# An attention and mixture-of-experts block on one Trainium2 core: ScalarE's exponential taken two query tiles ahead, in the step in which its maximum is made

## The chip, the core and the metric

The kernel runs on one core of a Trainium2 chip. The metric is the device time of one execution in microseconds (us). The core has five engines that run side by side and meet through semaphores: TensorE (PE in the profile, its weight loads PEld), VectorE (DVE), ScalarE (ACT), GpSimd (POOL) and SyncE (SP), whose queue starts the DMA transfers. Each engine works through its own instructions in program order.

## What is computed

One transformer block over x of 2 x 1024 tokens of width 256: a modulated layer norm, causal attention with 16 heads of 128, and a layer of 8 experts of rank 128 with the top 2 chosen for each token. The attention is the part that matters here:

```python
h = _layernorm(x, axis=-1) * (1 + ca) + sa
q = jnp.einsum('bpd,hde->bphe', h, W_Q) + b_Q      # k and v alike
scores = jnp.einsum('bqhe,bkhe->bhqk', q, k) / ATTN_SCALE
scores = jnp.where(causal, scores, IGNORE)
attn = jax.nn.softmax(scores, axis=-1)
z = jnp.einsum('bkhe,bhqk->bqhe', v, attn)
x = x + ga * (jnp.einsum('bqhe,hed->bqd', z, W_O) + b_O)
```

All products are made in near float32 precision: each operand is split into a high and a low part (hi and lo), and a product is three matmuls, hi x hi, lo x hi and hi x lo.

## The kernel before

The 16 heads are worked off in 8 pairs (`pair(i, ...)`; pairs 1 to 6 are a loop on each engine). A pair has 4 units u (2 batches x 2 heads), and a unit has 8 steps q, one for each tile of 128 queries; tile q has (q + 1) x 128 key columns. So a pair has 32 steps. `schedule` yields the steps, and `AHEAD` is 2. In step t, counted through all units, each engine issues:

- TensorE: `score` of tile t+2 into one of two PSUM tiles (`s_tile`), after the exponential of tile t has read it; then the step's pieces.
- VectorE: `maximum` of tile t+2 (L1091 mask and maximum of the diagonal block, L1094 maximum of the rest, L1098 `neg_max`), `invert` of tile t+1 (L1104, the inverse of the exponentials' sum, `inv_sum`), the lo copies of the step's pieces (L1122 `q_lo`, `k_lo`; L1145 `z_lo`), and `half_lo` of tile t (L1137, the low half of the probabilities, in fp16).
- ScalarE: `exponential` of tile t+1 (L987, it reads `s_tile` and `neg_max`, and writes `probs` and their sum), then the hi copies of the step's pieces (L996 `q_hi`, `k_hi`; L1012 `z_hi`; L1001 values; L1017 out projection).
- GpSimd: `half_hi` of tile t+1 (L685, and L687 `inv_scaled`), splits of weights at the start of units, and additions.
- SyncE: the two DMA transposes of tile t's halves into `pT`, which TensorE needs for z.

The pieces of a step are matmul groups beside the scores, set by hand in tables:

```python
PIECES_EVEN = [(0, "wo", 0), (1, "wo", 1), (2, "proj", 0), (3, "proj", 1), (4, "z", 1), (5, "z", 0),
               (6, "wo", 2), (6, "proj", 2), (7, "proj", 3), (7, "wo", 3)]
```

The odd units have `v` where the even ones have `wo`; ScalarE and VectorE take z one step later than TensorE makes it, in steps 5 and 6. A first unit with transposes of h (`h1`) and a last unit with the second norm (`h2`) have tables of their own. A hi copy on ScalarE reads the piece's PSUM bank; the lo copy on VectorE reads the bank and the hi copy. It is the lo copy (or for `v` and `wo` ScalarE's copy) that makes the bank free for the next piece but one.

`probs`, `halves`, `neg_max` and the sums have 4 slots each, by q modulo 4. The exponential of a tile waits for its maximum and for `half_lo` of the tile four before.

Of the kernel before, what the change touches and what calls it, by code (L numbers as in the profile page):

```python
# [69 lines left out]
def pieces_of(first, last, u):  # L70
    if last and u == UNITS - 1:
        return numbered(PIECES_END)
    if first and u == 0:
        return numbered(PIECES_START)
    return numbered(PIECES[u % 2])


def wait(eng, sem, value):

    if isinstance(value, int) and value <= 0:  # L80
        return
    eng.wait_ge(sem, value)
# [388 lines left out]
def attend(nc, sb, sem, g):  # L471
# [10 lines left out]
    AHEAD, SLOTS = 2, 4  # L482
    with ExitStack() as scope:
# [44 lines left out]
        def tiles_to(i, u, q):  # L528
            return UNITS * QT * i + QT * u + q + 1
# [20 lines left out]
        def after(i, u, q, n):  # L550

            t = QT * u + q + n
            return i + t // (UNITS * QT), t // QT % UNITS, t % QT
# [7 lines left out]
        def target(i, u, what, k):  # L561

            if what == "z":
                return (i, u) if k == 0 else before_unit(i, u)
            if what == "proj":
                return next_unit(i, u)
            if what == "v":
                return (i, 1) if u == 1 else (i + 1, 0)
            if what in ("h1", "h2", "router"):
                return (0, 0)  # L570
            return {0: (i - 1, 1), 2: (i, 0), 3: (i, 1)}[u]
# [6 lines left out]
        def bank_free(eng, i, u, n, first, last):  # L578

            def same(pieces):  # L580
                return [(what, k) for m, (_, what, k) in pieces if m is not None and m % 2 == n % 2]

            here = same([(m, x) for m, x in pieces_of(first, last, u) if m is not None and m < n])
            if here:
                bi, bu, (what, k) = i, u, here[-1]
            elif first and u == 0:
                wait(eng, LEFT["v"], v_to(0, 0, 2 + n % 2))
                return
            else:
                bi, bu = before_unit(i, u)  # L590
                what, k = same(pieces_of(first and bu == u - 1, False, bu))[-1]
            wait(eng, LEFT[what], COUNT[what](*target(bi, bu, what, k), k))

        def schedule(first, last, late=True):


            for u in range(UNITS):
                for q in range(QT):
                    pieces = [(n, what, k) for n, (at, what, k) in pieces_of(first, last, u) if at + (late and what == "z") == q]
                    left = QT * (UNITS - u) - q - 1 if last else QT  # L600
                    yield u, q, pieces, left >= AHEAD, left >= 1

        def bank_of(n, k):
            return z_bank[k] if n is None else p_bank[n % 2]
# [20 lines left out]
        with nc.Block() as block:  # L625
# [52 lines left out]
            def _(pool):  # L678
# [46 lines left out]

                def pair(i, first, last):
                    for u, q, _, _, more in schedule(first, last):
                        if (u, q) == (1, 0):

# [249 lines left out]
            def _(act):  # L979
                act_spare = (S["mask_ready"], [act.alloc_register(f"act_until_{n}") for n in range(2)])  # L980
                def exponential(i, u, q):
                    s = q % SLOTS
                    w = (q + 1) * P
                    wait(act, S["max_ready"], tiles_to(i, u, q))
                    bi, bu, bq = after(i, u, q, -SLOTS)
                    wait(act, S["half_lo"], tiles_to(bi, bu, bq))
                    nc.scalar.activation(probs[s][:, 0:w], s_tiles[q % 2][:, 0:w], ACT.Exp, bias=neg_max[:, s:s + 1],  # L987
                                         scale=SCALE, accum_out=row_sum[:, s:s + 1]).then_inc(S["exp_done"], 1)
# [10 lines left out]
                def take_values(bank, i, b, k):  # L999
                    wait_apart(act, act_spare, (S["v_psum"], v_to(i, b, k)), (S["v_lo"], v_to(i, b, k) - 2))  # L1000
                    nc.scalar.activation(v_out[k % 2], bank[:, :], ACT.Copy, scale=v_scale[:, bass.ds(i, 1)]).then_inc(S["v_out"], 1)  # L1001

                def square_values(i):
                    wait_apart(act, act_spare, (S["raw_qkv_in"], 16 * (i + 1)), (S["norm_psum"], i))
                    nc.scalar.activation(squares[:, :, :].rearrange("p c n -> p (c n)"), raw_qkv[:, 2, :],
                                         ACT.Square).then_inc(S["wv_squares"], 1)
# [32 lines left out]
                TAKE = {"proj": hi_projection, "v": take_values, "z": hi_z, "h1": hi_h1, "h2": hi_h2, "wo": take_projected}  # L1039

                def pair(i, first, last):
                    for u, q, pieces, _, more in schedule(first, last):
                        if more:
                            exponential(*after(i, u, q, 1))
                        if first and (u, q) == (1, 0):
                            act.wait_ge(S["h1_lo"], NORM1_BANKS - EARLY)
                        if last and (u, q) == FIRST_UP_AT:
                            act.wait_ge(g["wa_in"], 16)
                            nc.scalar.activation(w_a_first[0], raw[:, 0:FIRST * KC * RANK], ACT.Copy).then_inc(S["first_up_hi"], 1)
                        if last and (u, q) in SQUARE_AT:  # L1050

                            n = SQUARE_AT.index((u, q))
                            act.wait_ge(S["h2_full"], KC * (n + 1))
                            act.wait_ge(S["res_ready"], 4)
                            nc.scalar.activation(square[n], full[n], ACT.Square).then_inc(S["squared"], 1)
                        for n, what, k in pieces:
                            if what in TAKE and not (what == "wo" and last and u == UNITS - 1):
                                TAKE[what](bank_of(n, k), *target(i, u, what, k), k)
                        if not last and (u, q) == (2, 1):
                            square_values(i)  # L1060
# [3 lines left out]
                    hi_h1(z_bank[k], 0, 0, EARLY + k)  # L1064
                for k in range(2):
                    take_values(p_bank[k % 2], 0, 0, k)
                exponential(0, 0, 0)
                for k in range(2, 4):
                    hi_projection(p_bank[k % 2], 0, 0, k)
                for k in range(2, 4):  # L1070
                    take_values(p_bank[k % 2], 0, 0, k)
                pair(0, True, False)
                with act.Fori(1, PAIRS - 1) as i:
                    pair(i, False, False)
                pair(PAIRS - 1, False, True)
                act.wait_ge(S["ex_first"], 1)
                nc.scalar.activation(choice["ex"], choice["ex"], ACT.Exp)
# [3 lines left out]
            def _(dve):  # L1081
# [37 lines left out]
                def lo_projection(bank, i, u, k):  # L1119
                    kind, _, dst = proj_target(u, k)  # L1120
                    wait(dve, S["proj_hi"], proj_to(i, u, k))
                    v.scalar_tensor_tensor(out=dst[1][:, :], in0=bank[:, :], scalar=bias_of(kind, i, u % 2),  # L1122
                                           in1=dst[0][:, :].bitcast(F32), op0=ALU.add, op1=ALU.subtract).then_inc(S["proj_lo"], 1)
# [604 lines left out]
```

## Time and profile before

| | before |
|---|---|
| median of 3 runs | 1035.39 us (1034.97 to 1035.54) |
| the profiled execution | 1034.97 us, span 1033.2 us |
| PE busy | 936.6 us, 91% of the span |
| DVE busy | 809.6 us, 78% |
| POOL busy | 658.8 us, 64% |
| ACT busy | 481.6 us, 47% |
| SP's transposes | 512, 2.6 us from issue to landing (median) |

Busy time is the time in which an engine had an instruction under way. The span is that of the profile; the execution's time has a little around it. The attention lies between 36 and about 884 us, ahead of it are norms and modulation, behind it the experts. The granted clock of TensorE is given as a share of full speed.

### The profile page before, as it was taken

The page shows a single profiled execution, that of the slowest core. Times are in us where ns is not written, and L with a number is a line of the kernel's source. Part 1 is how long each engine was busy: PE and PEld are TensorE (multiplying, and loading weights), DVE is VectorE, ACT ScalarE, POOL GpSimd, SP SyncE. Part 2 cuts the span into 40 slices and gives each one's busy share as a digit, 9 for nine tenths or more (in the row PEclk, how much of TensorE's full clock was granted, in tenths as well). Part 3 has the DMA queues.
Part 4 walks back from the last instruction along what each step waited for, and adds up shares of the span by engine and source line. Part 5 has one row for each costly group of instructions (what it writes and reads, how often), then busy time and mean ns, then how long its engine had stood idle before and what let it go on. Part 6 is the DMA issues. An engine that isn't in the chain of part 4 may idle for free. (4 is left out here: it accounts for less than half of the span.)

```text
span 1033.2 us, 20161 instructions
## 1 busy us (share of the span) xinstructions
PE 936.6 (91%) x5441; PEld 739.0 (72%) x5441; DVE 809.6 (78%) x2114; ACT 481.6 (47%) x953; POOL 658.8 (64%) x851
## 2 busy tenths in 40 slices
PE   5889898989999999999999999999999995888997
PEld 5677676767777677777777777777777674667886
DVE  7588786887788778877887788778879978677666
ACT  2465454544554455445554454445544443233432
POOL 2468675766676767676767676767676776244534
PEclk9899999999999999999999999999999997798999
DMA  5255455555544454445544554455445572420001
GB/s 174 58 89 96 89 132 89 95 91 97 127 93 90 91 129 96 89 87 128 101 84 87 128 101 85 89 128 99 87 86 102 133 134 55 77 72 1 22 21 41
DMA packets 322102, 94.80 MB, mean 92 GB/s; under 512 B 312433, under 2 KB 318705, under 8 KB 321905
## 3 DMA queue, kind: packets, MB, share of 16 engines
q1 hardware_dynamic: 322032, 94.08, 44.1%
q14 instruction: 51, 0.41, 0.1%
q8 instruction: 19, 0.31, 0.1%
HBM read 16.42 MB, written 2.10 MB: 18 GB/s over the span
## 5 line engine op out<-in xcount | busy, mean ns | idle before, releaser
L685 POOL TENSOR_SCALAR halves<-probs,inv_sum 128x128 f16<-128x128 f32 (+7 forms) x256 | 222.8, 870 | 256.2 <-issue 171.4
L1137 DVE SCALAR_TENSOR_TENSOR halves<-probs,inv_scaled,halves 128x128 f16<-128x128 f32 (+7 forms) x256 | 264.5, 1033 | 45.3 <-POOL inv_scaled L687 45.0
L987 ACT ACTIVATE probs<-s_tile,neg_max 128x128 f32<-128x128 f32 (+7 forms) x256 | 188.9, 738 | 200.1 <-DVE neg_max L1098 199.3
L1094 DVE TENSOR_REDUCE m_rest<-s_tile 128x1 f32<-128x128 f32 (+6 forms) x224 | 153.1, 684 | 0.0
L814 PE MATMUL s_tile<-k_hi,q_hi 128*128 128x512 f32 (+3 forms) x384 | 139.5, 363 | 13.7 <-ACT probs L987 13.2
L814 PE MATMUL z_bank<-pT,v_hi 128*128 128x512 f16 (+3 forms) x384 | 127.2, 331 | 23.1 <-DMA pT<-halves 22.0
L815 PE MATMUL s_tile<-k_lo,q_hi 128*128 128x512 f32 (+3 forms) x384 | 134.2, 349 | 0.0
L816 PE MATMUL s_tile<-k_hi,q_lo 128*128 128x512 f32 (+3 forms) x384 | 133.5, 348 | 0.0
L815 PE MATMUL z_bank<-pT,v_hi 128*128 128x512 f16 (+3 forms) x384 | 126.7, 330 | 0.0
L816 PE MATMUL z_bank<-pT,v_lo 128*128 128x512 f16 (+3 forms) x384 | 123.3, 330 | 0.0
L814 PE MATMUL p_bank<-h_hi,w_qkv_hi 128*128 128x512 f32 x256 | 104.2, 407 | 15.0 <-POOL w_qkv_lo L718 10.0
L1091 DVE CUSTOM_DVE_ANT_0 s_tile<-s_tile,mask 128x128 f32<-128x128 f32 x256 | 74.6, 291 | 53.9 <-PE s_tile L816 52.5
L815 PE MATMUL p_bank<-h_lo,w_qkv_hi 128*128 128x512 f32 x256 | 101.5, 397 | 0.0
L816 PE MATMUL p_bank<-h_hi,w_qkv_lo 128*128 128x512 f32 x256 | 100.9, 394 | 0.0
L814 PEld LDWEIGHTS s_tile<-k_hi,q_hi 128*128 128x128 f32 x384 | 73.6, 192 | 31.5 <-ACT probs L987 21.8
L695 POOL TENSOR_TENSOR acc<-acc,projected 128x512 f32<-128x512 f32 x60 | 92.8, 1546 | 0.0
L814 PEld LDWEIGHTS z_bank<-pT,v_hi 128*128 128x128 f16 x384 | 37.8, 98 | 67.5 <-issue 40.4
L814 PE MATMUL p_bank<-w_o_hi,z_hi 128*128 128x256 f32 x256 | 77.5, 303 | 9.1 <-DVE z_lo L1145 4.7
L687 POOL TENSOR_SCALAR inv_scaled<-inv_sum 128x1 f32<-128x1 f32 x256 | 84.9, 332 | 0.0
L703 POOL TENSOR_TENSOR v_lo<-x_first,v_hi 128x512 f16<-128x512 f32 x64 | 78.1, 1220 | 5.5
L815 PEld LDWEIGHTS s_tile<-k_lo,q_hi 128*128 128x128 f32 x384 | 73.9, 193 | 8.5
L816 PEld LDWEIGHTS s_tile<-k_hi,q_lo 128*128 128x128 f32 x384 | 73.4, 191 | 8.5
(228 smaller groups left out, 2264.2 us busy)
## 6 DMA issues: line engine op xcount, KB each, us to landing
pT<-halves SPq DMA_TRANSPOSE x512, 2.6
raw<-in_wqkv SPq DMA_DIRECT2D x7, 768.0 KB, 4.9
raw<-in_wo SPq DMA_DIRECT2D x8, 256.0 KB, 2.9
out<-acc SPq DMA_DIRECT2D x3, 512.0 KB, 3.0
acc<-in_x SPq DMA_DIRECT2D x2, 512.0 KB, 4.9
wm<-in_wmod SPq DMA_DIRECT2D x1, 1024.0 KB, 9.0
acc<-in_x SPq DMA_DIRECT2D x1, 1024.0 KB, 11.2
raw<-in_wa SPq DMA_DIRECT2D x1, 1024.0 KB, 5.3
```

Of the source, the lines that this page charges most:

```text
L685: pool.tensor_scalar(halves[s][:, 0, 0:q + 1, :], probs[s][:, 0:(q + 1) * P].rearrange("p (k n) -> p k n", n=P), inv_sum[:, s:s + 1], P_SC ...
L687: pool.tensor_scalar(inv_scaled[:, s:s + 1], inv_sum[:, s:s + 1], P_SCALE, None, ALU.mult).then_inc(S["inv_scaled"], 1)
L695: pool.tensor_tensor(dst, dst, projected[k % 2][:, :], ALU.add).then_inc(S["wo_added"], 1)
L703: pool.tensor_tensor(lo, v_out[k % 2], hi, ALU.subtract).then_inc(S["v_lo"], 1)
L814: mm(dst, a[0], b[0], start=start, stop=False)
L815: mm(dst, a[0], b[1], start=False, stop=False)
L816: return mm(dst, a[1], b[0], start=False, stop=stop)
L987: nc.scalar.activation(probs[s][:, 0:w], s_tiles[q % 2][:, 0:w], ACT.Exp, bias=neg_max[:, s:s + 1], scale=SCALE, accum_out=row_sum[:, s:s ...
L1091: v.tensor_tensor_reduce(out=diag, in0=diag, in1=mask[:, :], scale=1.0, scalar=-3e38, op0=ALU.add, op1=ALU.max, accum_out=m_diag[:, s:s + ...
L1094: v.tensor_reduce(out=m_rest[:, s:s + 1], in_=t[:, 0:q * P], axis=AX.X, op=ALU.max).then_inc(S["partial_max"], 1)
L1137: v.scalar_tensor_tensor(out=halves[s][:, 1, 0:q + 1, :], in0=probs[s][:, 0:(q + 1) * P].rearrange("p (k n) -> p k n", n=P), scalar=inv_sc ...
```

## The change

ScalarE's steps take another tile: in step t the exponential of tile t+2, so far that of tile t+1. Ahead of the first step the exponentials of the first two tiles are made, so far of one. Nothing else is edited; VectorE, TensorE, GpSimd and SyncE keep their instructions and their order.

```diff
                 def pair(i, first, last):
-                    for u, q, pieces, _, more in schedule(first, last):
-                        if more:
-                            exponential(*after(i, u, q, 1))
+                    for u, q, pieces, ahead, _ in schedule(first, last):
+                        if ahead:
+                            exponential(*after(i, u, q, AHEAD))
...
                 for k in range(2):
                     take_values(p_bank[k % 2], 0, 0, k)
-                exponential(0, 0, 0)
+                for q in range(AHEAD):
+                    exponential(0, 0, q)
                 for k in range(2, 4):
                     hi_projection(p_bank[k % 2], 0, 0, k)
```

On ScalarE, before, steps 2 to 6 of an even unit (the third of a pair) stand like this; the step begins with its exponential, and the last number is the width in columns:

```order
L987 ACTIVATE probs,row_sum<-s_tile,neg_max 128x512 [waits half_lo,max_ready]
L996 ACTIVATE q_hi<-p_bank,biases 128x512 [waits scores,proj_psum]
L987 ACTIVATE probs,row_sum<-s_tile,neg_max 128x640 [waits half_lo,max_ready]
L996 ACTIVATE k_1_hi<-p_bank,biases 128x512 [waits scores,proj_psum]
L987 ACTIVATE probs,row_sum<-s_tile,neg_max 128x768 [waits half_lo,max_ready]
L987 ACTIVATE probs,row_sum<-s_tile,neg_max 128x896 [waits half_lo,max_ready]
L1012 ACTIVATE z_hi<-z_bank,biases 128x512 [waits z_psum]
L987 ACTIVATE probs,row_sum<-s_tile,neg_max 128x1024 [waits half_lo,max_ready]
L1012 ACTIVATE z_hi<-z_bank,biases 128x512 [waits wo_psum,z_psum]
L1017 ACTIVATE projected<-p_bank,v_back 128x512 [waits wo_added,wo_psum]
L996 ACTIVATE k_hi<-p_bank,biases 128x512 [waits scores,proj_psum]
```

In the changed kernel the same five steps on ScalarE are:

```order
L987 ACTIVATE probs,row_sum<-s_tile,neg_max 128x640 [waits half_lo,max_ready]
L996 ACTIVATE q_hi<-p_bank,biases 128x512 [waits scores,proj_psum]
L987 ACTIVATE probs,row_sum<-s_tile,neg_max 128x768 [waits half_lo,max_ready]
L996 ACTIVATE k_1_hi<-p_bank,biases 128x512 [waits scores,proj_psum]
L987 ACTIVATE probs,row_sum<-s_tile,neg_max 128x896 [waits half_lo,max_ready]
L987 ACTIVATE probs,row_sum<-s_tile,neg_max 128x1024 [waits half_lo,max_ready]
L1012 ACTIVATE z_hi<-z_bank,biases 128x512 [waits z_psum]
L987 ACTIVATE probs,row_sum<-s_tile,neg_max 128x128 [waits half_lo,max_ready]
L1012 ACTIVATE z_hi<-z_bank,biases 128x512 [waits wo_psum,z_psum]
L1017 ACTIVATE projected<-p_bank,v_back 128x512 [waits wo_added,wo_psum]
L996 ACTIVATE k_hi<-p_bank,biases 128x512 [waits scores,proj_psum]
```

Each exponential has moved ahead of the hi copies of one step: the one of 640 columns stood between q_hi and k_1_hi and stands ahead of q_hi now.

On VectorE, step 3 of the same unit stands as before (the row with m_rest, L1094 of before, belongs to the maximum of the tile of 768 columns):

```order
L1091 ISA s_tile,m_diag<-s_tile,mask 128x128
L1091 ISA m_diag 128x1
L1094 TENSOR_REDUCE m_rest<-s_tile 128x1
L1098 TENSOR_SCALAR neg_max<-m_diag,m_rest 128x1
L1104 RECIPROCAL inv_sum<-row_sum 128x1
L1122 SCALAR_TENSOR_TENSOR k_1_lo<-p_bank,biases,k_1_hi 128x512
L1137 SCALAR_TENSOR_TENSOR halves<-probs,inv_scaled,halves 128x512
```

Nothing moved here: k_1_lo reads k_1_hi, which on ScalarE stood behind the exponential of the tile of 640 columns and now stands behind that of 768 columns, whose neg_max is the fourth row of this step.

## Rows read from the trace of the kernel before

**Rows 1.** Windows by head pair: length, busy time by engine, granted clock, DMA, GB/s.

```profile
36.00:142.00 106.00, 96.07 (x541) 74.90 (x540) 87.06 (x234) 55.65 (x111) 73.14 (x98) 0.97 0.44 81
142.00:249.50 107.50, 99.71 (x578) 76.41 (x578) 85.03 (x218) 51.73 (x105) 72.12 (x96) 0.98 0.52 99
249.50:353.90 104.40, 98.73 (x579) 76.27 (x578) 83.68 (x218) 52.13 (x106) 72.44 (x96) 1.00 0.49 100
...
667.20:771.50 104.30, 98.65 (x580) 76.25 (x579) 83.66 (x218) 52.09 (x107) 72.63 (x97) 1.00 0.50 101
771.50:884.00 112.50, 95.02 (x546) 73.02 (x545) 97.46 (x260) 51.40 (x104) 75.56 (x104) 0.94 0.52 105
```

**Rows 2.** Waits of VectorE, 458.35 to 562.76 us: total, times, longest.

```profile
DVE s_tile L1091 <- PE s_tile L816: 7.0, 5, 2.1
DVE halves L1137 <- POOL inv_scaled L687: 6.3, 3, 3.3
DVE k_lo L1122 <- ACT k_hi L996: 4.6, 4, 1.8
DVE q_lo L1122 <- ACT q_hi L996: 1.1, 1, 1.1
```

**Rows 3.** Waits for exponentials in front of scores, whole run.

```profile
PEld s_tile L814 <- ACT probs L987: 21.8, 27, 3.4
PE s_tile L814 <- ACT probs L987: 13.2, 12, 3.0
```

**Rows 4.** Timeline of VectorE, then ScalarE, 531 us: start, length, idle time before.

```profile
531.17 0.21 DVE L1098 TENSOR_SCALAR neg_max<-m_diag,m_rest 128x1 f32<-128x1 f32 x1
531.30 0.15 DVE L1104 RECIPROCAL inv_sum<-row_sum 128x1 f32<-128x1 f32 x1
531.37 0.73 DVE L1145 SCALAR_TENSOR_TENSOR z_lo<-z_bank,biases,z_hi 128x512 fp32r<-128x512 f32 x1
532.02 1.40 DVE L1137 SCALAR_TENSOR_TENSOR halves<-probs,inv_scaled,halves 128x768 f16<-128x768 f32 x1
...
531.42 1.12 ACT L987 ACTIVATE probs<-s_tile,neg_max 128x1024 f32<-128x1024 f32 x1 [0.64 <-DVE neg_max L1098]
...
532.53 0.68 ACT L1012 ACTIVATE z_hi<-z_bank,biases 128x512 fp32r<-128x512 f32 x1
```

**Rows 5.** Timeline, a hi copy and the lo copy behind it, 509 us.

```profile
508.92 0.69 ACT L996 ACTIVATE k_hi<-p_bank,biases 128x512 fp32r<-128x512 f32 x1 [0.70 <-PE p_bank L816]
...
509.64 0.75 DVE L1122 SCALAR_TENSOR_TENSOR k_lo<-p_bank,biases,k_hi 128x512 fp32r<-128x512 f32 x1 [0.66 <-ACT k_hi L996]
```

**Rows 6.** Groups by form, whole run: the exponential's shortest and longest form.

```profile
L987 ACT ACTIVATE probs<-s_tile,neg_max 128x1024 f32<-128x1024 f32 x32 | 35.7, 1116 | 52.8 <-DVE neg_max L1098 52.8
...
L987 ACT ACTIVATE probs<-s_tile,neg_max 128x128 f32<-128x128 f32 x32 | 11.5, 360 | 0.4 <-DVE neg_max L1098 0.4
```

**Rows 7.** Timeline of ScalarE, 517 us: two copies, one behind the other.

```profile
516.88 0.69 ACT L1017 ACTIVATE projected<-p_bank,v_back 128x512 f32<-128x512 f32 x1 [0.80 <-issue]
517.46 0.62 ACT L1005 ACTIVATE squares<-raw 128x512 fp32r<-128x512 f32 x1
```

**Rows 8.** The page's half_lo group, then four forms of it, 458.4 to 562.8 us.

```profile
L1137 DVE SCALAR_TENSOR_TENSOR halves<-probs,inv_scaled,halves 128x128 f16<-128x128 f32 (+7 forms) x256 | 264.5, 1033 | 45.3 <-POOL inv_scaled L687 45.0
...
L1137 DVE SCALAR_TENSOR_TENSOR halves<-probs,inv_scaled,halves 128x768 f16<-128x768 f32 x4 | 5.5, 1386 | 0.0
L1137 DVE SCALAR_TENSOR_TENSOR halves<-probs,inv_scaled,halves 128x896 f16<-128x896 f32 x4 | 4.6, 1144 | 0.0
L1137 DVE SCALAR_TENSOR_TENSOR halves<-probs,inv_scaled,halves 128x512 f16<-128x512 f32 x4 | 4.3, 1063 | 0.0
L1137 DVE SCALAR_TENSOR_TENSOR halves<-probs,inv_scaled,halves 128x640 f16<-128x640 f32 x4 | 3.5, 866 | 0.0
```

**Rows 9.** Window of 860 to 870 us (columns of rows 1), and a timeline row of PE there.

```profile
860.00:870.00 10.00, 3.32 (x11) 2.89 (x12) 8.61 (x24) 0.79 (x3) 7.57 (x10) 0.50 0.14 28
...
868.86 1.09 PE L911 MATMUL p_bank<-ident,xn_first 128*128 128x128 f32 x4 [6.65 <-DVE xn_first L1186]
```

## The prediction

> **What bounds the kernel now.** I read the table of windows first. From 249.5 to 771.5 us five head pairs follow each other at 104.4 us each (104.4 in the first and 104.3 in the last window), and in each PE is busy for 98.8 (98.73 and 98.65) and DVE for 83.7 [rows 1]. So TensorE sets the pace there, at a granted clock of 1.00, and VectorE has some 20 us a pair to spare. Pair 0 (36 to 142 us) and pair 1 take 106.0 and 107.5, and the last pair to its last exponential 112.5. After 884 us come the experts, which the diff doesn't touch.
>
> Then the waits of VectorE in one pair [rows 2]: 7.0 us for scores, 6.3 for GpSimd's inv_scaled, 4.6 and 1.1 for ScalarE's hi copies of projections. That is 19.0 us. 104.4 - 19.0 = 85.4 us is what VectorE's own instructions take in a pair one behind another: its busy time of 83.7 and 1.7 of gaps. Below I take busy time + 1.7 for the other pairs as well.
>
> TensorE's waits over the whole run say what the change may give: its score matmuls waited for an exponential for 13.2 us in 12 cases, and its weight loads for 21.8 in 27 [rows 3].
>
> **What moves on ScalarE, and who stands behind it.** No instruction is added or removed. The exponential of tile t+2 now stands at the head of step t on ScalarE, where that of tile t+1 stood. VectorE makes that maximum at the head of its own step t. Everything that ScalarE has to do in step t (k_hi, q_hi, z_hi, the copies of values and of out projections) is queued behind this wait, since ScalarE works in order. VectorE's lo copy of the same step needs ScalarE's hi copy. Before, ScalarE's exponential in step t hung on a maximum one whole step back, so hi copies could be ready when VectorE came. Now there is a closed chain within each such step: maximum(t+2) on VectorE, exponential(t+2) on ScalarE, hi copy on ScalarE, lo copy on VectorE, and only behind it half_lo(t) and the next maximum. No buffer can loosen it; it is program order on both engines.
>
> The price of one link comes from one step of the trace [rows 4]. neg_max starts at 531.17; the exponential starts 0.25 later (531.42), z_lo would start 0.20 later (531.37, z_hi lay ready). ScalarE's next operation starts 1.11 after the start of the 1024 wide exponential, which is its own duration of 1.12 less 0.01. A hi copy takes 0.69, and k_lo begins 0.03 behind it (508.92 + 0.69 = 509.61, k_lo at 509.64) [rows 5]. So VectorE's added wait at a lo copy is 0.25 + E + 0.69 + 0.03 - 0.20 = E + 0.77, E being the exponential's length: 0.36 at 128 columns and 1.12 at 1024 [rows 6], linear between (0.11 for each 128 columns).
>
> Lo copies stand in five of a unit's eight steps:
> - step 2, exponential of 640 columns: 0.78 + 0.77 = 1.55
> - step 3, 768 columns: 0.89 + 0.77 = 1.66
> - step 5, 1024 columns, z: 1.11 + 0.77 = 1.88
> - step 6, 128 columns, z: 0.35 + 0.77 = 1.12; then k_lo, for which ScalarE has a values or projection copy and k_hi behind z_hi. Copies follow each other at 0.58 (516.88, 517.46) [rows 7]; k_lo could start at 0.25 + 0.35 + 0.58 + 0.58 + 0.72 = 2.48 from neg_max, z_lo occupies VectorE to 0.20 + 1.12 + 0.65 = 1.97: 0.5 more, 0.6 taken, as some copies follow more slowly
> - step 7, 256 columns: 0.46 + 0.77 = 1.23
>
> That is 8.04 a unit and 32.2 us a pair, where VectorE now waits 5.7 for such copies. 85.4 + 32.2 = 117.6 us: with this, VectorE's chain with ScalarE is longer than TensorE's 104.4 and becomes the bound.
>
> **What else stands in the new pair.**
> - Waits for GpSimd, 6.3 now in three places, all at half_lo of step 1, behind a weight split. Between the cause (the sum of tile 0, step 7) and that half_lo VectorE now spends 1.23 more. 6.3 - 3 x 1.23 = 2.6. Bounds: 0 and 6.3.
> - Waits for scores, 7.0 now. TensorE has 119 - 99 = 20 us a pair of room and may start score t+2 as soon as exponential t is through, which is now a step earlier. Only the score of step 5, behind z's matmuls of step 4, stays close. I take 1.6. Bounds: 0 and 7.0.
> - half_lo gets shorter. It takes 1.063 at 512 columns and 1.386 at 768, but 0.866 at 640 and 1.144 at 896 [rows 8]; on the line through the last two, 0.73 and 1.00 would do. So the two are stretched by 0.33 and 0.38, where they overlap half_hi on GpSimd. In the new order half_lo of steps 3 and 5 starts some 2.5 us behind neg_max (0.20 + 1.66 + 0.65 in step 3), and half_hi, which inv_sum releases right behind neg_max, should then be over: 0.71 a unit, 2.8 a pair; I take 2.5, because GpSimd's other work moves too. Bounds: 0, and the whole stretch: the mean of all half_lo is 1.033 [rows 8], on the line at the mean width of 576 it would be 0.80, so 0.23 x 32 = 7.5.
>
> The Trainium skill (GPSIMD Engine Reference, 1. Specifications) says that GpSimd's interfaces to SBUF are shared with VectorE and that both contend when a VectorE instruction has two SBUF inputs. half_lo has two (probs and halves), and the 512 and 768 column rows agree; taken to the end, the rule gives the 7.5 of the bound if no overlap is left.
>
> A steady pair: 117.6 + 2.6 + 1.6 - 2.5 = 119.3, that is +14.9.
>
> **The sum.** Pairs 2 to 6: 5 x 14.9 = 74.5. Pair 1: 85.0 + 1.7 + 32.2 + 1.7 (the same last three terms) = 120.6 against 107.5: +13.1. Pair 0: 87.1 + 1.7 = 88.8 without waits; three units with 24.1; the first unit has h1 pieces with two ScalarE copies each (0.7 more a piece) in steps 2, 3, 5, 6 and a projection in step 4 (896 columns, 1.0 + 0.77), so 2.2 + 2.4 + 1.8 + 2.6 + 1.8 + 1.2 = 12.0; and 1.8 as above: 126.7 against 106.0, +20.7. Last pair: 97.5 + 1.7 = 99.2; three units 24.1; in the last one the h2 copies of steps 2 and 3 (0.6, as much of it is a wait already, and 2.3) and z_lo of step 5 behind the exponential and another copy (2.4): 5.3; other waits 3: 131.6 against 112.5, +19.1. Together 127.4. The profiled execution took 1034.97 us for a span of 1033.2, and the median of the three runs is 1035.39, 0.4 above it. 1034.97 + 127.4 = 1162.4; I say 1162.
>
> What TensorE gains (35.0 us of waits for exponentials [rows 3]) buys nothing: it is no longer what ends last. Experts, DMA transposes and weight loads keep their length; SP's queue only gets more time between transposes.
>
> **Rivals.**
> - *Light chain, 1088 us.* The same chain, but GpSimd no longer stretches any half_lo and both other waits vanish: 117.6 - 7.5 = 110.1, 9.2 less in each of 8 pairs, 74 less. For it: the stretch is real. Against it: GpSimd keeps its copies and splits beside half_lo of steps 0 to 2.
> - *Heavy chain, 1255 us.* The waits for scores and GpSimd stay whole and half_lo keeps its length: 117.6 + 13.3 = 130.9, 11.6 more in each of 8 pairs, 93 more. Against it: all of these waits exist because VectorE runs close behind the others, and now it runs behind.
> - *Faster, 1010 us.* TensorE's waits for exponentials go, at most 35.0 us; some 10 come back as waits for transposes. This decides if ScalarE's hi copies don't hold VectorE for more than it has to spare: under 19.0 us a pair, or 0.8 us for each of 24 lo copies. It needs hi copies done before the exponential of their step, which the program order forbids; the shortest wait above is already 1.12, but for the second one of step 6.
> - *Clock, 1360 us.* TensorE waits more, and its granted clock could fall. At 860 to 870 us it was busy for 3.32 of 10 us, with one gap of 6.65, and was granted 0.50 of full speed, which is 1.2 GHz [rows 9]. TensorE's 98.8 us of work fit into 119.3 until 21% of it runs at the lower level; with half of it there, a pair takes 148, 29 more than my forecast, in seven pairs some 200. The 20 us of room in a steady pair should fall apart into about two gaps in each of four units, 2.5 us each, far from that one. The Trainium skill (TensorE: Matmul & The Clock Gate, Part 1: The HAM clock gate) has the clock fall to half when the engine idles and rise again with work; the row agrees for a gap of over 6 us, and no row here shows a fall in the short waits of the steady pairs.
> - *No change.* ScalarE is busy for half the time, and if VectorE had 32 us to spare the order wouldn't matter. It has 19.
>
> **How the numbers follow.** Forecast 0.76, light chain 0.10, heavy chain 0.06, clock 0.02, faster 0.04, no change 0.02. The forecast's own spread comes from its three unsure terms: 2.5 to 6 us a pair either way is 20 to 48 us, and half of it in most cases. The range is 1115 to 1208; it leaves out the rivals' centres. A measurement of this kernel can tell 0.2% (2 us) from no change: faster 0.04, within 0.2% 0.02, slower 0.94.
>
> **What the new profile would show.** Right: steady pairs of about 119 us; in each, 20 to 24 waits of VectorE's k_lo, q_lo and z_lo for k_hi, q_hi and z_hi, 32 us together; z_lo some 2.1 us behind neg_max in step 5; the waits for exponentials in front of scores gone; PE busy under 90% of a steady pair at clock 1.00; 768 column half_lo near 1.0. Wrong: lo copies that start right behind inv_sum (then the hi copies were not behind the exponential), or a clock under 1.00 in the steady pairs. The size is off if half_lo keeps 1.39 at 768 columns, or if waits for inv_scaled stay at 6 us a pair.

## The result, and the profile after

The changed kernel takes 1161.73 us (median of 4 runs, 1160.39 to 1162.47) against 1035.18 us (4 runs): a ratio of 1.1222, 95% interval 1.1203 to 1.1242. The forecast was 1162 us.

The page of the changed kernel, busy time of two engines and the granted clock, and two of its cost groups (line engine op, out <- in, count | busy us, mean ns | idle before, releaser). L1099, L1105, L1123, L1138 and L1146 are L1098, L1104, L1122, L1137 and L1145 of before:

```profile
PE 951.1 (82%) x5441; PEld 748.5 (65%) x5441; DVE 803.7 (69%) x2114; ACT 468.8 (40%) x953; POOL 609.9 (53%) x851
...
PEclk9889999999998999999999999999999999679999
...
L1146 DVE SCALAR_TENSOR_TENSOR z_lo<-z_bank,biases,z_hi 128x512 fp32r<-128x512 f32 x64 | 48.1, 751 | 94.5 <-ACT z_hi L1012 94.5
L1123 DVE SCALAR_TENSOR_TENSOR q_lo<-p_bank,biases,q_hi 128x512 fp32r<-128x512 f32 x64 | 48.0, 751 | 89.1 <-ACT q_hi L996 89.1
```

No engine has more instructions than before; only TensorE's busy time rose, from 936.6 to 951.1 us, as its clock was lower in more stretches. VectorE, which waited for 4.3 and 13.9 us in front of z_lo and q_lo in the whole run before, now sits idle for 94.5 and 89.1 us in front of them, and TensorE is busy for 82% of the span, so far 91%.

Windows of three pairs of the changed kernel, columns as in [rows 1]:

```profile
289.00:410.80 121.80, 102.00 (x578) 78.88 (x578) 83.51 (x219) 50.55 (x105) 66.71 (x96) 0.97 0.43 86
410.80:530.60 119.80, 99.46 (x579) 76.52 (x578) 83.58 (x220) 50.43 (x105) 66.72 (x96) 1.00 0.44 88
530.60:650.30 119.70, 99.37 (x579) 76.49 (x578) 83.47 (x218) 50.44 (x105) 66.71 (x96) 1.00 0.45 88
```

A steady pair takes 119.7 us where it took 104.4, with nearly the same 83.5 us of VectorE (83.7 before) and 99.4 of TensorE (98.8) in it. In one steady pair the clock was 0.97, and it took 2 us more. VectorE's waits in the last of the three (total, times, longest), the answer to [rows 2]:

```profile
DVE z_lo L1146 <- ACT z_hi L1012: 11.7, 8, 1.9
DVE q_lo L1123 <- ACT q_hi L996: 11.0, 8, 1.7
DVE k_lo L1123 <- ACT k_hi L996: 8.7, 8, 1.8
DVE s_tile L1092 <- PE s_tile L816: 1.7, 2, 1.3
DVE halves L1138 <- POOL inv_scaled L687: 1.6, 1, 1.6
```

All 24 lo copies of the pair wait now, 31.4 us together; waits for scores and for GpSimd have shrunk to 3.3. The chain itself, step 5 at 635 us, VectorE and then ScalarE (start, length), the place of [rows 4]:

```profile
635.46 0.21 DVE L1099 TENSOR_SCALAR neg_max<-m_diag,m_rest 128x1 f32<-128x1 f32 x1
635.59 0.16 DVE L1105 RECIPROCAL inv_sum<-row_sum 128x1 f32<-128x1 f32 x1
637.53 0.75 DVE L1146 SCALAR_TENSOR_TENSOR z_lo<-z_bank,biases,z_hi 128x512 fp32r<-128x512 f32 x1 [1.78 <-ACT z_hi L1012]
638.20 1.01 DVE L1138 SCALAR_TENSOR_TENSOR halves<-probs,inv_scaled,halves 128x768 f16<-128x768 f32 x1
...
635.71 1.12 ACT L987 ACTIVATE probs<-s_tile,neg_max 128x1024 f32<-128x1024 f32 x1 [1.22 <-DVE neg_max L1099]
636.72 0.19 ACT L987 ACTIVATION_READ_ACCUMULATOR probs<-s_tile,neg_max 128x1 f32 x1
636.82 0.68 ACT L1012 ACTIVATE z_hi<-z_bank,biases 128x512 fp32r<-128x512 f32 x1
```

neg_max at 635.46, exponential at 635.71, z_hi at 636.82, z_lo at 637.53: 2.07 us, where 0.20 had been enough. ScalarE, too, had been idle (1.22) until neg_max came. Each engine waits for the other once in the step, and nothing of z's was missing.

TensorE's waits for exponentials over the whole run were 13.2 and 21.8 [rows 3]. Those after, and one that grew:

```profile
PE z_bank L814 <- DMA pT<-halves: 64.1, 33, 3.1
PEld s_tile L814 <- ACT probs L987: 18.4, 18, 4.7
PE s_tile L814 <- ACT probs L987: 11.9, 11, 4.2
```

They fell only by a little: exponentials now come late because VectorE does (ScalarE's waits for neg_max grew from 199.3 to 561.4 us). TensorE waits for transposes instead, 64.1 us where it was 22.0, as half_lo ahead of them is late, and for q_lo, 46.0 us where it was 7.5.

### The profile page after: what moved, and what is told of

It is laid out like the page before. It is cut to its first block and busy times, and to the rows that moved or that the text cites. A ratio compares the mean times of both kernels' runs of the same rounds, so it can differ in the third digit from the quotient of the medians.

```text
span 1159.7 us, 20161 instructions
## 1 busy us (share of the span) xinstructions
PE 951.1 (82%) x5441; PEld 748.5 (65%) x5441; DVE 803.7 (69%) x2114; ACT 468.8 (40%) x953; POOL 609.9 (53%) x851
## 5 line engine op out<-in xcount | busy, mean ns | idle before, releaser
L685 POOL TENSOR_SCALAR halves<-probs,inv_sum 128x128 f16<-128x128 f32 (+7 forms) x256 | 210.9, 824 | 434.4 <-issue 279.4
L987 ACT ACTIVATE probs<-s_tile,neg_max 128x128 f32<-128x128 f32 (+7 forms) x256 | 189.9, 742 | 561.9 <-DVE neg_max L1099 561.4
L1138 DVE SCALAR_TENSOR_TENSOR halves<-probs,inv_scaled,halves 128x128 f16<-128x128 f32 (+7 forms) x256 | 256.4, 1001 | 11.4 <-POOL inv_scaled L687 11.1
L814 PE MATMUL z_bank<-pT,v_hi 128*128 128x512 f16 (+3 forms) x384 | 127.9, 333 | 64.1 <-DMA pT<-halves 64.1
L814 PE MATMUL p_bank<-h_hi,w_qkv_hi 128*128 128x512 f32 x256 | 107.0, 418 | 35.0 <-ACT x_first L1001 18.7
L1146 DVE SCALAR_TENSOR_TENSOR z_lo<-z_bank,biases,z_hi 128x512 fp32r<-128x512 f32 x64 | 48.1, 751 | 94.5 <-ACT z_hi L1012 94.5
L1123 DVE SCALAR_TENSOR_TENSOR q_lo<-p_bank,biases,q_hi 128x512 fp32r<-128x512 f32 x64 | 48.0, 751 | 89.1 <-ACT q_hi L996 89.1
L1123 DVE SCALAR_TENSOR_TENSOR k_lo<-p_bank,biases,k_hi 128x512 fp32r<-128x512 f32 x64 | 48.0, 751 | 69.4 <-ACT k_hi L996 69.4
L814 PE MATMUL p_bank<-w_qkv_hi,h_hi 128*128 128x256 f32 x256 | 75.3, 294 | 20.7 <-DVE q_lo L1123 20.4
L814 PEld LDWEIGHTS p_bank<-w_o_hi,z_hi 128*128 128x128 f32 x256 | 50.1, 196 | 55.6 <-issue 34.9
```

What stands on the lines that cost most here:

```text
L685: pool.tensor_scalar(halves[s][:, 0, 0:q + 1, :], probs[s][:, 0:(q + 1) * P].rearrange("p (k n) -> p k n", n=P), inv_sum[:, s:s + 1], P_SC ...
L814: mm(dst, a[0], b[0], start=start, stop=False)
L1138: v.scalar_tensor_tensor(out=halves[s][:, 1, 0:q + 1, :], in0=probs[s][:, 0:(q + 1) * P].rearrange("p (k n) -> p k n", n=P), scalar=inv_sc ...
L1146: v.scalar_tensor_tensor(out=lo, in0=bank[:, :], scalar=bias_of(2, i, head), in1=hi.bitcast(F32), op0=ALU.add, op1=ALU.subtract).then_inc( ...
```

## Experiments

All ratios are to the kernel before, on the same chip. Its median was 1032 to 1035 us on the chips used, so times of different runs are compared by their ratios; 0.01 is about 10 us. An early exponential is that of tile t+2 at the head of step t; a late one stands behind the step's pieces, which is the order of before.

### Early in step 5 alone

```diff
+                        if ahead and q in HOIST:
+                            exponential(*after(i, u, q, AHEAD))
                         ...
                         for n, what, k in pieces:
                             ...
+                        if ahead and q not in HOIST:
+                            exponential(*after(i, u, q, AHEAD))
```

HOIST is (5,).

> The exponential of tile t+2 stands ahead of the step's hi copies in step 5 of each unit alone (the widest one, 1024 columns, ahead of z_hi); in all other steps it stands behind them, as before the change. Theory (a closed chain from VectorE's maximum over ScalarE's exponential and hi copy to VectorE's lo copy, paid only beyond what VectorE has to spare): the lo copy of step 5 waits 1.8 us, 7.2 a pair, of which VectorE has most to spare, since it waits for scores in that step anyway: 1035 to 1050 us. Rival (an early exponential costs by itself, in proportion to how many are early): 1.88 of the 8.04 us of links a unit, so 0.23 of the change's 126.5 us: 1065 us.

Measured: 1073.20 us, ratio 1.0370 (1.0335 to 1.0404). Both numbers of the expectation are too low. VectorE's waits in a pair (109.3 us long):

```profile
DVE z_lo L1149 <- ACT z_hi L1013: 7.3, 4, 1.9
DVE s_tile L1095 <- PE s_tile L817: 6.9, 5, 2.1
DVE halves L1141 <- POOL inv_scaled L688: 6.3, 3, 3.3
DVE k_lo L1126 <- ACT k_hi L997: 3.6, 2, 1.9
DVE q_lo L1126 <- ACT q_hi L997: 1.1, 1, 1.1
```

The link costs 7.3 us a pair, near the 4 x 1.88 = 7.5 worked out. But nothing pays for it: the waits for scores stay at 6.9 and those for GpSimd at 6.3 (7.0 and 6.3 in [rows 2]). Only k_lo's fell by 1.0, and half_lo got shorter. So VectorE's 19 us of waits are no store from which a new wait can be taken. TensorE's waits for z_lo in the same pair, first before, then with this edit:

```profile
PE p_bank L814 <- DVE z_lo L1145: 0.2, 1, 0.2
```

```profile
PE p_bank L815 <- DVE z_lo L1149: 3.6, 2, 2.2
```

In the even units the out projection of step 6 reads the z of step 5. TensorE therefore gets late with VectorE, and the waits for scores further on stay what they were. The lengths of the four units, measured from half_lo of tile 0 to the next, show it: 24.4, 24.6, 26.8, 28.6 us before and 26.3, 25.3, 28.4, 29.3 here, so 1.9 and 1.6 more in the even units and 0.7 in the odd ones.

### Early in step 5, odd units alone

The same with `q in HOIST and u % 2`.

> As the run with step 5 alone, but the exponential is early in the odd units only, where TensorE's pieces of step 6 don't need the z_lo of step 5. In the run with all four units, even units grew by 1.9 and 1.6 us and odd ones by 0.7. Theory (the wait is passed on whole where TensorE waits for that z_lo, and in part where it doesn't): +1.4 us a pair, 11 us in all, 1043 to 1048 us. Rival (each unit's wait counts alike): half of 38 us, 1053 us.

Measured: 1044.47 us, ratio 1.0092 (1.0059 to 1.0124), about 10 us more, as expected; units of 24.4, 25.3, 26.8 and 29.3 us. A wait of 1.8 us costs 0.7 where TensorE doesn't need that z_lo, and 1.6 to 1.9 where it does.

### Early in steps 2, 3 and 5

HOIST is (2, 3, 5).

> Early exponentials in steps 2, 3 and 5 of each unit (640, 768 and 1024 columns). Theory: 5.1 us of waits a unit, 20.4 a pair, where VectorE has 19 to spare, some of which stays taken by waits for inv_scaled (6.3) and k_hi (4.6): 85.4 + 20.4 + 4.6 + 6.3 - 2.8 = 113.9 us a steady pair, 1035 + 8 x 9.5 = 1110 us. Rival (TensorE's clock or its waits make the loss, VectorE's waits only follow): no such sum holds, and the loss comes where TensorE's gaps are long.

Measured: 1132.42 us, ratio 1.0925 (1.0883 to 1.0966), some 21 us above the sum. Most steady pairs take 116.5 us, 2.6 more than expected: waits for scores of 2.4 us stayed, which the sum had left out, and k_lo waits for 12.0 us a pair in the place of 6.6 + 4.6. One steady pair takes 118.5 us; in it the granted clock is 0.96 where the others have 0.99, and k_lo waits for 14.2 us, up to 3.8 at once. The rest of the 21 us lies in the first and the last pair above all, and stays open (the trace is that of an execution of 1142.74 us).

### Early in all steps but 5

HOIST is (0, 1, 2, 3, 4, 6, 7): the change without its widest link.

> Early exponentials in all steps but 5, where z_hi stands ahead of the exponential of 1024 columns. Theory of the closed chains: the 1.88 us of z_lo's wait go from each unit and nothing else, 7.5 a pair of the 119.8: 112.3 us a pair, 1162 - 60 = 1102 us (1092 to 1112). Rival (step 5 alone took 38 us in the run with only it, so the loss is not a sum over links, and another part of it remains elsewhere): 1162 - 38 = 1124 us.

Measured: 1127.40 us, ratio 1.0934 (1.0887 to 1.0981). The expectation's 1092 to 1112 is missed; the rival's 1124 is nearer. By the ratios (0.1222 less 0.0934) the exponential of step 5 is worth 30 us in the full change, less than either had said. Waits of a pair, here 115.3 us (in turns with 116.8), and its half_lo of 768 columns:

```profile
DVE q_lo L1126 <- ACT q_hi L997: 11.0, 8, 1.7
DVE k_lo L1126 <- ACT k_hi L997: 9.9, 8, 1.8
DVE z_lo L1149 <- ACT z_hi L1013: 4.4, 4, 1.2
...
L1141 DVE SCALAR_TENSOR_TENSOR halves<-probs,inv_scaled,halves 128x768 f16<-128x768 f32 x4 | 5.5, 1384 | 0.0
```

z_lo's waits fell by 7.3 as they should. But k_lo's rose by 1.2, and half_lo of 768 columns went from 4.0 back to 5.5 us, since GpSimd is at work again when it starts. 119.7 - 7.3 + 1.2 + 1.5 = 115.1. So a link's net worth here is its wait less the stretch that it removes from half_lo.

### half_lo ahead of the lo copies

```diff
                         if more:
                             invert(*after(i, u, q, 1))
+                        half_lo(i, u, q)
                         ...
                         for n, what, k in pieces:
                             ...
-                        half_lo(i, u, q)
```

On the changed kernel:

> The changed kernel, with VectorE's half_lo(t) put ahead of the step's lo copies (behind inv_sum). ScalarE's order is that of the change. Theory: half_lo (0.6 to 1.3 us) now lies beside the exponential and the hi copy, so of the links' 8.04 us a unit some 3.0 stay (0.8, 0.9, 0.9, 0.5 and 0): 85.4 + 12.0 + 2.6 + 1.0 = 101 us a pair, under TensorE's pace; the loss is gone, and with fewer waits for exponentials the kernel takes 1010 to 1040 us. Rival (the early exponential itself costs, through buffers, GpSimd or the clock): stays above 1100 us.

Measured: 1091.91 us, ratio 1.0554 (1.0517 to 1.0591): 69 of the 127 us are gone, with ScalarE's order untouched. The rival named for it ("stays above 1100") is out, but the expected 1010 to 1040 is missed. What is left, VectorE's waits in a pair of 112.7 us:

```profile
DVE s_tile L1092 <- PE s_tile L816: 9.4, 7, 2.7
DVE k_lo L1123 <- ACT k_hi L996: 9.1, 8, 3.0
DVE z_lo L1146 <- ACT z_hi L1012: 4.1, 5, 1.0
...
DVE q_lo L1123 <- ACT q_hi L996: 2.1, 2, 1.1
```

z_lo and q_lo wait for 6.2 us where it was 22.7: the exponential now runs beside half_lo. k_lo waits as before the edit. TensorE's timeline shows why (start, length, idle before):

```profile
505.90 0.28 PE L816 MATMUL s_tile<-k_hi,q_lo 128*128 128x128 f32 x1
508.69 0.38 PE L814 MATMUL p_bank<-w_o_hi,z_hi 128*128 128x256 f32 x1 [2.51 <-DVE z_lo L1146]
...
510.28 0.63 PE L814 MATMUL p_bank<-h_hi,w_qkv_hi 128*128 128x512 f32 x1
510.71 0.63 PE L815 MATMUL p_bank<-h_lo,w_qkv_hi 128*128 128x512 f32 x1
```

The out projection of step 6 (TensorE's waits for z_lo are 5.6 us in this pair) waited 2.51 us for z_lo, which stood behind half_lo and behind z_hi, which stood behind the 1024 column exponential. Then the projection behind it, which k_lo needs, ran at half clock: starts 0.43 us apart for 512 columns, 0.23 at full clock. The windows around it:

```profile
505.00:510.00 5.00, 2.49 (x23) 2.23 (x21) 3.92 (x10) 2.60 (x6) 2.44 (x3) 1.00 0.64 125
510.00:513.00 3.00, 3.00 (x11) 2.42 (x10) 1.02 (x2) 0.93 (x2) 1.44 (x2) 0.52 0.88 112
```

The same edit on the kernel before:

> The kernel before, with half_lo(t) ahead of the step's lo copies: what the edit of the run above does alone. Theory: VectorE waits less for hi copies, but lo copies come up to 1.3 us later, for which TensorE's next pieces wait: 1030 to 1050 us.

Measured: 1022.74 us, ratio 0.9887 (0.9852 to 0.9923), better than expected. TensorE's waits for z_lo rose (0.2 to 2.5 us a pair), but its waits for transposes fell (1.7 to 0.9), half_lo took less time (VectorE is busy for 80.3 us a pair instead of 83.7), and pairs take 103.5 us.

This edit is thus worth 12 us by itself, in the order of before. Between the two kernels that have it the early exponentials cost 1.0554 - 0.9887 = 0.0667, 69 us; between the two that don't, 127 us. So it takes away 58 us of what the early exponentials cost, not 69.

### half_lo first, early in all steps but 5

> The same, and half_lo ahead of the lo copies in all steps. In the run with half_lo first and all exponentials early, a unit's z_lo of step 5 came late and TensorE's next out projection waited up to 3.1 us for it, 5.6 and 2.7 us a pair. Theory (that loop, over z_hi behind the exponential, is what was left of the loss): 1035 to 1050 us. Rival (the other early exponentials hold the rest): 1070 us or more.

Measured: 1046.77 us, ratio 1.0131 (1.0085 to 1.0176). So 44 of the 57 us that the run with all exponentials early had over the kernel before hung on the one exponential ahead of z_hi in step 5, as expected. The other early ones are not free even so: the kernel before with half_lo first takes 0.9887, so they still cost 0.0244, 25 us.

### half_lo first but in step 5, on the kernel before

```diff
+    HALF_FIRST = (0, 1, 2, 3, 4, 6, 7)
```

In step 5 half_lo stays behind the lo copy.

> The kernel before, with half_lo ahead of the lo copies in all steps but 5. TensorE's next piece waits for the z_lo of step 5 in the even units, and half_lo ahead of it delays it by 1.0 us. Theory: the 4 us a pair that TensorE waited for z_lo shrink by half: 1008 to 1020 us. Rival: z_lo is not what it is about, and half_lo of step 5 then comes late for the transposes: 1022 us or more.

Measured: 1013.36 us, ratio 0.9818 (0.9786 to 0.9850). This beats both kernels, with ScalarE's order of before. Pairs of 102.1 us; TensorE's waits for z_lo in one:

```profile
PE p_bank L815 <- DVE z_lo L1146: 0.8, 2, 0.6
```

### Early in steps 0 and 1, alone and with the last

HOIST is (0, 1), ahead of copies without a lo copy behind them.

> Early exponentials in steps 0 and 1 of each unit alone, ahead of the copies of values and of out projections, which have no lo copy behind them. Theory: no wait for VectorE, and scores of tiles 4 and 5 may start earlier: 1030 to 1037 us. Rival (early exponentials cost by themselves): two of eight steps, 1060 us.

Measured: 1032.99 us, ratio 0.9998 (0.9982 to 1.0013), as expected.

> As the last one, and early exponentials in steps 0 and 1, ahead of copies that have no lo copy behind them. Expected: within 3 us of the last one, as these two early exponentials changed nothing by themselves.

Measured: 1012.72 us, ratio 0.9813 (0.9777 to 0.9849), the same as without it. An early exponential costs nothing where no lo copy stands behind it, and gives nothing either.

### One more activation behind each exponential

```diff
+                    wait(act, S["padded"], tiles_to(i, u, q) - 1)
+                    nc.scalar.activation(padding[:, :], ident[:, :], ACT.Copy).then_inc(S["padded"], 1)
```

On the changed kernel:

> The changed kernel with one more activation on ScalarE right behind each exponential (a copy of 128 x 128 into a tile that nobody reads; some 0.26 us until the next operation can start). Theory: each of the five lo steps of a unit has a closed chain, so each gets longer by this time: 5 x 4 x 0.26 = 5.2 us a pair, 42 us in 8 pairs, 1204 us (1195 to 1215). Rival (ScalarE is under half busy, so its work is hidden): 1162 us.

Measured: 1187.81 us, ratio 1.1488 (1.1466 to 1.1509), 0.0266 or 27 us above the changed kernel. That is far from the rival's 1162, but below the expected 1195 to 1215. On ScalarE it delays the hi copy by 0.21 us, not by 0.26 (start, length):

```profile
604.32 0.31 ACT L991 ACTIVATE padding<-ident 128x128 f32<-128x128 f32 x1
604.53 0.69 ACT L999 ACTIVATE q_hi<-p_bank,biases 128x512 fp32r<-128x512 f32 x1
```

The lo copies' waits in a pair of 122.0 us:

```profile
DVE z_lo L1149 <- ACT z_hi L1015: 13.2, 8, 2.1
DVE q_lo L1126 <- ACT q_hi L999: 12.6, 8, 1.9
DVE k_lo L1126 <- ACT k_hi L999: 9.0, 8, 1.9
```

They grew by 3.4 us, near the 20 x 0.21 = 4.2 of five links in four units. But half_lo got shorter again (VectorE is busy for 81.3 us, so far 83.5), so this pair is only 2.3 us longer than 119.7. The pairs in turn with it take 123.8 us, and in them k_lo waits for 10.9 us. The granted clock was 0.947 over the run, so far 0.966. An estimate: 8 x 2.3 = 18 of the 27 us are the longer chain; the rest goes with the lower clock and with the first and the last pair, and wasn't separated.

On the kernel before:

> The kernel before with the same additional activation behind each exponential. Theory: no closed chain, ScalarE has time to spare: 1035 to 1043 us. Rival (ScalarE's length counts in either order): as much as in the changed kernel, 1077 us.

Measured: 1035.47 us, ratio 1.0009 (0.9985 to 1.0034). The same 77 us of additional work on ScalarE cost 27 us in one order, and in the other nothing that the runs could tell from zero.

## Why the prediction was right

**The closed chain** is shown, by four kinds of runs: more time on ScalarE behind the exponential counts in the new order alone (27 us against none); early exponentials without a lo copy behind them cost nothing; those with one cost as soon as there is one of them in a unit; and half_lo beside the exponential brings their cost from 127 down to 69 us without touching ScalarE.

**The price of a link.** E + 0.77, with the 0.20 that stood between the two before, gives 2.08 us from neg_max to z_lo in step 5; it is 2.07. All lo copies: 32.2 us a pair forecast, 31.4 measured (12.0 and 11.7 for z, 11.1 and 11.0 for q, 9.0 and 8.7 for k).

**The other terms of a steady pair.** Forecast: GpSimd 2.6, scores 1.6, half_lo -2.5. Measured: 1.6, 1.7, and half_lo's relief was mis-sized. Its forms, in 530.6 to 650.3 us, against [rows 8]:

```profile
L1138 DVE SCALAR_TENSOR_TENSOR halves<-probs,inv_scaled,halves 128x1024 f16<-128x1024 f32 x4 | 6.1, 1526 | 0.0
...
L1138 DVE SCALAR_TENSOR_TENSOR halves<-probs,inv_scaled,halves 128x768 f16<-128x768 f32 x4 | 4.0, 1008 | 0.0
L1138 DVE SCALAR_TENSOR_TENSOR halves<-probs,inv_scaled,halves 128x128 f16<-128x128 f32 x4 | 4.0, 994 | 0.0
...
L1138 DVE SCALAR_TENSOR_TENSOR halves<-probs,inv_scaled,halves 128x512 f16<-128x512 f32 x4 | 3.0, 742 | 0.0
```

512 and 768 columns came down to 0.742 and 1.008 (0.73 and 1.00 forecast), 2.8 us a pair. But most of it is given back elsewhere: 128 columns now take 0.994 and 1024 columns 1.526, where the same window as in [rows 8] had 0.619 and 1.276 before. Over all eight widths half_lo takes 32.6 us a pair instead of 33.0, a relief of 0.4 in the place of 2.5, and VectorE's busy time in a pair is 83.5 us, 0.2 less than before. This miss of 2.1 us was met by two the other way, the lo copies (0.8 less than forecast) and GpSimd (1.0 less): 119.3 forecast, 119.7 measured.

**The sum over pairs.** From half_lo of tile 0 to the same place four units on, before and after:

| stretch | before | after | more | forecast |
|---|---|---|---|---|
| pair 0 | 104.8 | 126.3 | 21.5 | 20.7 |
| pair 1 | 109.5 | 119.9 | 10.4 | 13.1 |
| pair 2 | 104.4 | 121.8 | 17.4 | 14.9 |
| pairs 3 to 5, each | 104.4 | 119.8 | 15.4 | 14.9 |
| pair 6 | 102.1 | 118.3 | 16.2 | 14.9 |
| last pair to the end | 256.4 | 271.3 | 14.9 | 19.1 |

The rows don't begin where the forecast's windows did, so the ends shift a little from row to row; the last pair was set too high by some 4 us and pair 1 by 3, pairs 2 to 6 too low by 5 in all and pair 0 by 1. That the total came within 1 us is luck: the mechanism and its price were right, the terms were right to a few us each.

**What was wrong in the reasoning.** "This decides if ScalarE's hi copies don't hold VectorE for more than it has to spare: under 19.0 us a pair", the rival on the faster side, took VectorE's waits as a reserve. Step 5 alone brought 7.3 us of waits and cost 4.9 a pair. It did no harm to the number, since the forecast lay where all links are closed, but it made the expectation of the single step wrong. The prediction also gave as a sign against it a clock under 1.00 in the steady pairs; one of them had 0.97. And the waits for exponentials were not gone, as forecast, but only from 35.0 to 30.3 us.

**Contention.** The prediction took the stretched forms of half_lo for those that overlap half_hi on GpSimd. That reading doesn't hold. Steps 4 and 5 of before (half_lo of 640 columns; the row of 768 stands in [rows 4]), then half_hi of step 5 in the changed kernel, with nothing on VectorE beside it:

```profile
529.06 0.87 DVE L1137 SCALAR_TENSOR_TENSOR halves<-probs,inv_scaled,halves 128x640 f16<-128x640 f32 x1
529.30 1.40 POOL L685 TENSOR_SCALAR halves<-probs,inv_sum 128x768 f16<-128x768 f32 x1 [1.49 <-issue]
531.61 1.01 POOL L685 TENSOR_SCALAR halves<-probs,inv_sum 128x896 f16<-128x896 f32 x1 [0.74 <-issue]
...
635.90 1.02 POOL L685 TENSOR_SCALAR halves<-probs,inv_sum 128x896 f16<-128x896 f32 x1 [0.74 <-issue]
```

In step 4 half_lo started first and kept its 0.87 us, though half_hi ran beside it for 0.63; half_hi took 1.40 us for 768 columns, where 896 columns alone take 1.02. In step 5 half_hi started first (531.61) and kept its 1.01, and half_lo (532.02) took 1.40 instead of 1.01. The one that started second got longer. In pairs 2 to 6 of before, 50 half_lo started with no GpSimd instruction under way, and none was more than 0.05 us longer than the shortest of its width in the two traces; 110 started behind one, and 80 were. In the changed kernel it is none of 90, and 50 of 70. So what a new order does to half_lo hangs on who starts first. The Trainium skill (GPSIMD Engine Reference, 1. Specifications) has a VectorE instruction with two SBUF inputs contend with GpSimd; the trace agrees, 1.40 against 1.01 us at 768 columns, but overlap alone doesn't tell which of the two pays.

**What stays open.** The clock's share. The pairs at 1.00 take 15.4 us more than before, so most of the loss comes without it. In the one steady pair at 0.97 the 2 us more are k_lo's waits, 10.7 us where the others have 8.7. TensorE's busy time rose by 14.5 us over the run with the same instructions; as an estimate, the lower clock added no more than that directly. No run held the clock while leaving the order, so what part of it is in the 127 us, mainly in the first and last pair, wasn't separated.

## What to carry to other kernels

Before an operation is put ahead of others in an in-order queue, look what it waits for: if that is made at the head of the very step, all that stands behind it in the queue gets that wait, and the engine that made it may wait for one of them in turn. Such a loop puts its full latency into each step as a wait, and half-idle engines don't help. What the kernel loses by it can be less (7.3 us of waits in step 5 alone cost 4.9 a pair). To break it, give the waiting engine other work between the two ends (here half_lo ahead of the lo copies), but leave the one operation free that the busiest engine waits for (z_lo in step 5). Idle time of an engine isn't a reserve if another engine takes over its delay.

## What the runs showed of the hardware

TensorE's granted clock fell behind a wait shorter than the 6.65 us one of [rows 9]. In the run with half_lo first TensorE waited for 2.51 us and worked again from 508.69; from 510.1, 1.4 us later, its 512 column matmuls started 0.43 us apart, and the window of 510 to 513 us was granted 0.52 of full speed. In the five microseconds ahead of it TensorE had been busy for 2.49. The prediction had held the clock's fall for unlikely in waits of 2 to 3 us. The Trainium skill (TensorE: Matmul & The Clock Gate, Part 1: The HAM clock gate) has a gate set the clock by how busy the engine has been of late; the trace agrees, and the fall came more readily than the one gap of before let expect.

A VectorE instruction with two SBUF inputs and a GpSimd instruction beside it did not slow each other alike: the one that started second took longer (half_lo of 768 columns 1.40 instead of 1.01 us, half_hi of 768 columns 1.40 where 896 alone take 1.02), and the first kept its time.
